# A four-layer graph network on one core: setup blocks reordered, parameters laid out by the host, running sums split into tiles

**Profiler page.** How to read it: one execution, slowest core, us unless ns; L and a number is a source line. 1 busy time by engine, 2 the same in 40 slices (tenths; PEclk the granted TensorE clock), 3 DMA queues, 4 the chain that set the end, 5 groups by cost and what they waited for, 6 DMA issues and landing times. The chain is left out here.

```text
span 3549.8 us, 51087 instructions
## 1 busy us (share of the span) xinstructions
PE 2851.2 (80%) x15142; PEld 2011.8 (57%) x15142; DVE 2295.6 (65%) x6279; ACT 2177.6 (61%) x4818; POOL 2050.9 (58%) x1911
## 2 busy tenths in 40 slices
PE   0298868899976867878788999999767649999897
PEld 0176645778855555555566766666545524444465
DVE  2767746556678687776886767767786522333488
ACT  0177658767644656656577777767766414444596
POOL 0178867758664665655647868787855747270000
PEclk9999989999988888988899999999988769999999
DMA  3175487667665212212126646566656754462398
GB/s 106 54 212 161 126 251 226 178 182 220 190 191 163 83 58 77 71 51 75 50 73 186 205 146 193 164 185 190 176 168 185 214 147 152 132 198 83 123 330 279
DMA packets 674259, 555.10 MB, mean 156 GB/s; under 512 B 60591, under 2 KB 550534, under 8 KB 673841
## 3 DMA queue, kind: packets, MB, share of 16 engines
q1 hardware_dynamic: 625988, 469.12, 43.5%
q0 software_dynamic: 48000, 82.71, 8.9%
HBM read 327.63 MB, written 233.32 MB: 158 GB/s over the span
## 5 line engine op out<-in xcount | busy, mean ns | idle before, releaser
L1055 POOL DMA_INDIRECT arena<-mpn_table,idx x400 | 431.2, 1078 | 116.4 <-issue 110.6
L1042 ACT ACTIVATE dense_x<-dense_rows,dense_shift,dense_rstd 128x128 f32<-128x128 f32 x880 | 360.1, 484 | 41.2 <-DVE dense_shift L1035 40.7
L650 PE MATMUL bank<-ident,arena 128*128 128x128 f32 x1700 | 266.4, 295 | 129.5 <-DMA arena<-mpn_table,idx 43.1
L1763 DVE TENSOR_TENSOR arena<-arena 128x512 f32<-128x512 f32 x350 | 285.6, 823 | 104.5 <-ACT arena L1578 66.9
L650 PEld LDWEIGHTS bank<-ident,arena 128*128 128x128 f32 x1700 | 211.2, 152 | 201.6 <-issue 128.0
L1572 ACT COPY arena<-bank 128x512 f32<-128x512 f32 x375 | 211.8, 582 | 151.8 <-PE bank L650 83.0
L1768 DVE TENSOR_TENSOR_SCAN arena<-arena 128x512 f32<-128x512 f32 x192 | 272.2, 1418 | 37.9 <-ACT arena L1578 19.9
L2265 ACT ACTIVATE hidden<-bank,bn 128x512 f32<-128x512 f32 x196 | 152.1, 776 | 210.5 <-PE bank L675 202.8
L662 PE MATMUL bank<-bias,ones_bf 128*128 128x512 bf16 (+1 forms) x519 | 205.6, 396 | 93.1 <-ACT dense_cols L1578 23.2
L2282 DVE BATCH_NORM_STATS2 ystat<-bank 128x6 f32<-128x512 f32 x98 | 68.3, 697 | 324.3 <-PE bank L675 324.3
L1055 POOL DMA_INDIRECT arena<-gcn_table,idx x200 | 191.9, 959 | 98.4 <-issue 65.7
(11 more groups left out here) (299 smaller groups left out, 7925.9 us busy)
## 6 DMA issues: line engine op xcount, KB each, us to landing
arena<-keep_row SPq DMA_DIRECT2D x225, 256.0 KB, 4.5
gcn_table<-arena SPq DMA_DIRECT2D x150, 256.0 KB, 3.5
mpn_table<-arena SPq DMA_DIRECT2D x150, 256.0 KB, 3.1
arena<-gcn_table SPq DMA_DIRECT2D x125, 256.0 KB, 4.0
arena<-mpn_table SPq DMA_DIRECT2D x100, 256.0 KB, 3.7
dense_rows<-in_x SPq DMA_DIRECT2D x97, 256.0 KB, 3.6
x_nodes<-dense_x SPq DMA_DIRECT2D x97, 256.0 KB, 3.9
z_nodes<-dense_hidden SPq DMA_DIRECT2D x97, 256.0 KB, 3.5
```

What stands on the lines that cost most here:

```text
L650: ins = nc.tensor.transpose(bank[:, j * P:(j + 1) * P], src[0:P, j, :], ident[0:P, 0:P])
L1042: ins = nc.scalar.activation(to[0:P, j, :], rows_[0:P, j, :], ACTF.Identity, bias=shift[:, j:j + 1], scale=rstd[:, j:j + 1])
L1055: return nc.gpsimd.indirect_dma_start(out=to, out_offset=None, in_=frm, in_offset=bass.IndirectOffsetOnAxis(ap=index, axis=0))
L1763: return nc.vector.tensor_tensor(out_, in0, in1, op)
```

**Starting point.**

| What | Before |
| --- | --- |
| median time, three runs | 3557.48 us |
| time of the profiled execution | 3551.47 us |
| span of its profile | 3549.8 us |
| TensorE busy in the span | 2851.2 us, 80% |
| VectorE, ScalarE, GpSimd busy | 2295.6, 2177.6, 2050.9 us |
| TensorE busy from 0 to 60 us | 2.06 us |
| TensorE busy from 60 to 141.5 us | 0 us |
| edge attribute copy, 6250 KB | issued at 58.89 us, 22.3 us to landing |
| first DMA issue of the tile loads | 60.20 us |
| parameter loads, issues on SyncE's queue | one every 0.47 us or so (5.27, 5.74, 6.20, 6.67 us) |
| mean granted clock of TensorE | 0.927 |

**Task.**

```python
# L0, GCN with self loops, three layers W0, W1, W2
m = (h @ W)[src] * (dinv[src] * dinv[dst])[:, None];  h = segment_sum(m, dst) + b   # relu between, result + x
# L1, GAT with self loops, 4 heads of 64
h = (x @ W).reshape(n, 4, 64)
e = leaky_relu((h * att_src).sum(-1)[src] + (h * att_dst).sum(-1)[dst], 0.2)
alpha = softmax of e over the edges of each dst
out = relu(segment_sum(h[src] * alpha, dst) + bias) @ fc_w + fc_b
# L2, message passing, 4 rounds
state = relu(x @ Wi + bi)
message = relu(state @ Wm[r] + bm[r]);  aggregated = segment_sum(message[src], dst)
state = state + relu(aggregated @ Wu[r] + bu[r])
# L3, GIN with edge attributes
z = (1 + eps) * h + segment_sum(relu(h[src] + edge_attr), dst)
out = relu(batchnorm(relu(batchnorm(z @ W1, g1, b1)) @ W2, g2, b2)) + h
```

**Patch.** The edges are loaded first over SyncE's queue; the parameters come as fewer, larger transfers over ScalarE's queue, four of them laid out by the host, and are waited for only in the third block, where the arithmetic on them now stands (its own lines are unchanged, and cut below). The writes of the pads move into the first block. The copy of the edge attributes moves from the second block into the third, behind the tile loads. The two scans over one line become four scans over tiles of 100 x 128 (count, product, and both backwards); the last column of each is brought to one partition by TensorE, scanned there as carries of 100 elements, and brought back. The round trips of these lines through DRAM are gone, except the write of `keep_row`. Nothing changes in the layers.

```diff
         loads.append((V2[:, :, :], a["L3_gnn_W2"].rearrange("(c i) o -> i c o", c=2)))
 
-        for c in range(2):
-            for h in range(HEADS):
-                at = HID * h + HC * c
...
-        column(cb[:, c_b1:c_b1 + 1], a["L0_gnn_b1"])
+        loads.append((Wg[:, :, :], a["gat_w"].rearrange("i (c o) -> i c o", c=2)))
+        loads.append((fcw[:, :, :], a["gat_fc"].rearrange("i (c o) -> i c o", c=2)))
+        loads.append((cb[:, :], a["columns"][:, 0:16]))
+        loads.append((bn[:, :], a["columns"][:, 16:32]))
+        row(rows[:, :, :].rearrange("p r d -> p (r d)"), a["row_bias"])
         row(rowb0[:, :], a["L0_gnn_b0"])
         row(rowb1[:, :], a["L0_gnn_b1"])
-        row(rows[:, row_b2, :], a["L0_gnn_b2"])
-        row(rows[:, slot_fc, :], a["L1_gnn_fc_b"])
-        row(rows[:, row_bi, :], a["L2_gnn_bi"])
-        for r in range(ROUNDS):
-            column(cb[:, c_bm + r:c_bm + r + 1], a["L2_gnn_bm"][r])
-            column(cb[:, c_bu + r:c_bu + r + 1], a["L2_gnn_bu"][r])
-            row(rows[:, row_bu + r, :], a["L2_gnn_bu"][r])
         row(eps1[:, :], a["L3_gnn_eps"])
 
         def tick(eng, name="pool_tick"):
...
+        flag = kept_tmp("flag", [1, 1], I32)
+        loads.append((wraw[:, :], a["L1_gnn_W"]))
+        row(attb[:, 0, :], a["L1_gnn_att_src"].rearrange("h f -> (h f)"))
+        row(attb[:, 1, :], a["L1_gnn_att_dst"].rearrange("h f -> (h f)"))
+
...
             with nc.Block() as block:
                 @block.sync
                 def _(sp):
-                    with nc.allow_non_contiguous_dma(reason="bias columns"):
+                    sp.dma_start(dA[:, :], a["dst"].rearrange("(p w) -> p w", w=EW)).then_inc(S("tiles_in"), 16)
+                    with nc.allow_non_contiguous_dma(reason="first destination of each row"):
+                        sp.dma_start(dN[0:EQ - 1, :], a["dst"][EW:E].rearrange("(p w) -> p w", w=EW)[:, 0:1]).then_inc(S("tiles_in"), 16)
+                    sp.dma_start(sA[:, :], a["src"].rearrange("(p w) -> p w", w=EW)).then_inc(S("tiles_in"), 16)
+                    sp.wait_ge(S("iotas"), S.at("iotas", 1))
+                    sp.dma_start(sorted_dst[E:EP + 128].rearrange("(o w) -> o w", o=1), pad_d[:, :]).then_inc(S("pads"), 16)
+                    sp.dma_start(sorted_src[E:EP + 128].rearrange("(o w) -> o w", o=1), pad_z[:, :]).then_inc(S("pads"), 16)
+                    sp.wait_ge(S("tiles_in"), S.at("tiles_in", 48))
+                    sp.wait_ge(S("pads"), S.at("pads", 32))
+
+                @block.scalar
+                def _(act):
+                    with nc.allow_non_contiguous_dma(reason="weights"):
                         for dst, src in loads:
-                            sp.dma_start(dst, src).then_inc(S("weights"), 16)
-                    sp.wait_ge(S("weights"), S.at("weights", 16 * len(loads)))
+                            nc.scalar.dma_start(dst, src).then_inc(S("weights"), 16)
 
...
-                    nc.gpsimd.iota(pad_d[:, :], [[1, PADS]], base=N + E, channel_multiplier=0).then_inc(S("iotas"), 1)
-                    nc.gpsimd.memset(pad_z[:, :], 0)
+                    nc.gpsimd.iota(pad_d[:, :], [[1, PADS]], base=N + E, channel_multiplier=0)
+                    nc.gpsimd.memset(pad_z[:, :], 0).then_inc(S("iotas"), 1)
...
-                    dve.wait_ge(S("weights"), S.at("weights", 16 * len(loads)))
-
-                    for i in range(2):
-                        ch.after(nc.vector.tensor_tensor(attp[:, i, :], wraw[:, :], attb[:, i, :], ALU.mult))
-                    ch.after(nc.vector.tensor_reduce(att4[:, 0:2, :].rearrange("p i h -> p (i h)"),
...
-
-                    dve.wait_ge(S("cum_p"), S.at("cum_p", 1))
-                    ch.after(nc.vector.tensor_tensor(cb[:, c_bm:c_bm + ROUNDS], cb[:, c_bm:c_bm + ROUNDS],
-                                                     pMisc[:, 0:ROUNDS], ALU.add))
-
...
                                                      dA[0:EQ - 1, EW - 1:EW], ALU.is_lt))
-                    nc.vector.tensor_reduce(violc[:, :], viol[:, :], AX.X, ALU.add).then_inc(S("violc"), 1)
-                    dve.wait_ge(S("viol_p"), S.at("viol_p", 1))
+                    nc.vector.tensor_reduce(violc[:, :], viol[:, :], AX.X, ALU.add).then_inc(S("index_ready"), 1)
+                    dve.wait_ge(S("index_p"), S.at("index_p", 1))
...
                 def _(sp):
-                    sp.dma_start(sorted_dst[E:EP + 128].rearrange("(o w) -> o w", o=1), pad_d[:,
-                                 :]).then_inc(S("pads"), 16)
-                    sp.dma_start(sorted_src[E:EP + 128].rearrange("(o w) -> o w", o=1), pad_z[:,
-                                 :]).then_inc(S("pads"), 16)
-                    sp.dma_start(attr_slots[E:EP, :], a["edge_attr_128"][0:EP - E, :]).then_inc(S("pads"), 16)
-                    sp.wait_ge(S("pads"), S.at("pads", 48))
                     unsorted = sp.value_load(flag[0:1, 0:1], min_val=0, max_val=E)
                     with sp.If(unsorted == 0):
                         for to, frm in ((sorted_dst, dA), (sorted_src, sA)):
                             sp.dma_start(to[0:E].rearrange("(p w) -> p w", w=EW), frm[:, :]).then_inc(S("copied"), 16)
                         sp.wait_ge(S("copied"), S.at("copied", 32))
-                        sp.dma_start(attr_slots[0:E, :], a["edge_attr_128"]).then_inc(S("attr_in"), 16)
 
 
...
-            one1 = tmp("one1", [1, 1])
+            keep_on = tmp("keep_on", [ET, 128])
+            run = tmp("run", [ET, 4, 128])
+            ends, carry = tmp("ends", [1, 4, ET]), tmp("carry", [1, 2, ET + 1])
+            carry_c = tmp("carry_c", [ET, 2])
...
                     sp.wait_ge(S("keep_ok"), S.at("keep_ok", 1))
                     sp.dma_start(as_tiles(keep_row), flags[:, 3, :]).then_inc(S("rows_io"), 16)
-                    sp.wait_ge(S("rows_io"), S.at("rows_io", 16))
-                    sp.dma_start(keep1[:, 0:EP], keep_row.rearrange("(o w) -> o w", o=1)).then_inc(S("rows_io"), 16)
-                    sp.wait_ge(S("rows_io"), S.at("rows_io", 32))
-                    sp.nop().then_inc(S("keep1_in"), 1)
-                    sp.wait_ge(S("count_ok"), S.at("count_ok", 1))
-                    sp.dma_start(count_row.rearrange("(o w) -> o w", o=1), count1[:, :]).then_inc(S("rows_io"), 16)
-                    sp.wait_ge(S("rows_io"), S.at("rows_io", 48))
-                    sp.dma_start(flags[:, 5, :], as_tiles(count_row)).then_inc(S("rows_io"), 16)
-                    sp.wait_ge(S("rows_io"), S.at("rows_io", 64))
-                    sp.wait_ge(S("way_ok"), S.at("way_ok", 1))
-                    sp.dma_start(way_row.rearrange("(o w) -> o w", o=1), way1[:, :]).then_inc(S("rows_io"), 16)
-                    sp.wait_ge(S("rows_io"), S.at("rows_io", 80))
-                    sp.dma_start(flags[:, 6, :], as_tiles(way_row)).then_inc(S("rows_io"), 16)
                     sp.wait_ge(S("none_ok"), S.at("none_ok", 1))
                     sp.dma_start(node_slot.rearrange("(p w) c -> p w c", p=NP_), none[:, :, :]).then_inc(S("none_out"), 16)
-                    sp.wait_ge(S("rows_io"), S.at("rows_io", 96))
+                    sp.dma_start(attr_slots[E:EP, :], a["edge_attr_128"][0:EP - E, :]).then_inc(S("pads"), 16)
+                    unsorted = sp.value_load(flag[0:1, 0:1], min_val=0, max_val=E)
+                    with sp.If(unsorted == 0):
+                        sp.dma_start(attr_slots[0:E, :], a["edge_attr_128"]).then_inc(S("attr_in"), 16)
+                    sp.wait_ge(S("rows_io"), S.at("rows_io", 16))
+                    sp.wait_ge(S("pads"), S.at("pads", 16))
                     sp.wait_ge(S("none_out"), S.at("none_out", 16))
 
                 @block.gpsimd
@@ -574,8 +506,7 @@
                 def _(dve):
                     ch = Chain(dve, "dve_setup")
                     nc.vector.memset(pT[0:1, 0:1], -1).then_inc(S("first_prev"), 1)
-                    nc.vector.memset(one1[:, :], 1.0)
-                    ch.after(nc.vector.memset(keep1[:, EP:EP + 1], 0.0))
+                    ch.after(nc.vector.memset(carry[:, :, :], 0.0))
                     ch.after(nc.vector.memset(none[:, :, :], -1.0))
                     nc.vector.memset(none[:, :, 1], 1.0).then_inc(S("none_ok"), 1)
                     dve.wait_ge(S("slot_iotas"), S.at("slot_iotas", 1))
@@ -585,6 +516,13 @@
                     dve.wait_ge(S("tiles_in"), S.at("tiles_in", 96))
                     nc.vector.tensor_tensor(flags[:, 3, :], dT[:, :], pT[:, :],
                                             ALU.is_equal).then_inc(S("keep_ok"), 1)
+                    dve.wait_ge(S("keep_ok"), S.at("keep_ok", 1))
+                    ch.after(nc.vector.tensor_tensor(keep_on[:, :], dT[:, :], nT[:, :], ALU.is_equal))
+                    one_b = onesc[0:ET, 0:1].to_broadcast([ET, 128])
+                    nc.vector.tensor_tensor_scan(run[:, 0, :], flags[:, 3, :], one_b, 0.0, ALU.mult, ALU.add)
```

(147 more changed lines are left out.)

34 lines of the change are left out of this document (4 added, 30 removed).

**After the run.** The kernel now needs 3.0% less time.

The changed kernel takes 3451.09 us (median of four runs, 3445.29 to 3457.48) against 3559.18 us for the kernel before (median of four runs, the three above and one more). The ratio is 0.9702, with a 95% interval of 0.9682 to 0.9722: faster by about 108 us, between 99 and 113 us by the interval. The profiled execution took 3454.86 us, its span is 3453.2 us.

A forecast was written before the change was run, and what follows sets the result against it. The prediction took the setup chain before the first dense matmul at 156.94 us as wholly on the path. Its new steps sum to 56 us, so 157 - 56 = 101 us off 3557 gives 3456 us, range 3435 to 3480.

The forecast's parts named there:

- first block, set by 19 issues on ScalarE: Start of setup, edges loaded first: about 10 us, from 19 parameter issues on ScalarE spaced about 0.47 us.
- second block, index writes: Setup after the first block: copying sorted indices, without pads or their wait, costs about 5 us, reaching 15 us.
- tile loads: Setup after the index copy: six tile loads cost about 6 us, not a 20.22 us wait, reaching 21 us.
- masks, scans, carries, two trips over TensorE: Setup after the tile loads: short scans with masks, casts, TensorE trips and carries cost 8 us, reaching 29 us.
- transposes and columns: Setup after the scans: transposes and columns add 4 us.
- parameter arithmetic, moved: Setup behind transposes and columns: the arithmetic is only moved and costs the same 15.7 us, reaching 49 us.
- last comparisons: End of setup before the first matmul: they take about 7 us as before, reaching 56 us.
- The scans: Setup running sums: scans of 128 elements in 100 partitions take a few tenths of a microsecond each, against 26.81 and 26.79.
- The attribute copy: Setup: issued about 24 us in, it lands inside the chain without holding up the first loads of x.
- The way to no gain: Layers: earlier start lowers clock from 0.97 to 0.86, costing 95 us, kernel about 3551 us; thought unlikely.

**Why the prediction was right, and what it had wrong.**

**The main cause.** Nothing of the layers ran before the setup was over, so the whole setup was on the path; its end moved from 156.97 to 54.35 us, 102.6 of the 108 us measured. The layers lasted 3392.8 us before and 3398.9 after. Over half of the 102.6 us are the running sums: with the two scans over one line of 12800 elements and their trips through DRAM put back, the layers began 58.0 us later and the kernel took 3511.86 us; with the tiled scans alone in the old kernel they began 58.4 us earlier and it took 3495.69 us, 0.984 of before. The old parameter loads, put back, cost 23.3 us, the attribute copy ahead of the tile loads 19.2 us. Together that is 100.5 us. No run tried what the 2.1 us left are; the pads' writes, which took from 51.93 to 56.28 us before and now run in the first block, may be among them.

**The sum.** The forecast was a start of the layers at 56 us, 101 us of gain, and 3456 us; measured were 54.35 us and 3451 us. (3557 less 101 is 3456: the lower time of the profiled run, which the forecast names, is not in that figure.) Term by term:

| Term | forecast, us | measured, us | from the timeline of after |
| --- | --- | --- | --- |
| first block, set by 19 issues on ScalarE | 10 | 11.5 | to the first index write at 11.53 |
| second block, index writes | 5 | 6.8 | 11.53 to 18.36 |
| tile loads | 6 | 4.0 | 18.36 to 22.39 |
| masks, scans, carries, two trips over TensorE | 8 | 5.65 | 22.39 to 28.04 |
| transposes and columns | 4 | 3.7 | 28.04 to 31.75 |
| parameter arithmetic, moved | 15.7 | 15.6 | 31.75 to 47.39 |
| last comparisons | 7 | 7.0 | 47.39 to 54.35 |

The first two terms were too low, by 3.3 us: the first index write came 1.3 us after ScalarE's last issue had ended, and the parameters are still landing during the index writes. The next two were too high, by 4.3 us. That these misses cancel to within 2 us is luck. Terms taken over unchanged from rows of before (the last three) were right to 0.3 us.

**The scans.** Their cost was read as 2.1 ns an element along one partition, so that 128 elements should take a few tenths of a microsecond however many partitions work. Measured: 0.40 to 0.42 us each for 100 x 128, about 0.27 us of it elements at that rate. The carries cost two scans of 0.35 and 0.33 us and two short trips over TensorE. The page "DVE: opcode table, instruction layouts, handler registers and perf-mode slots" of the Trainium skill says in its section on datapath and trigger behaviour that this scan runs at half throughput. The rows agree: 26.81 us for 12800 elements is 2.1 ns each, while a plain two-input operation on one partition took 2.70 us for 2450, 1.1 ns each.

**The attribute copy.** That it would land inside the chain and not delay the first loads of x was right: issued at 27.24 us (3 us later than forecast), with 22.2 us to landing, it ended at 49.4, and the first matmul on x came 2.7 us after its load was issued, as before (2.8 us). The forecast also took the 20.22 us as a wait behind the copy, and on one queue that is so: with the copy issued ahead of the tile loads on SyncE's queue, no packet but the copy's moved from 18.5 to 39 us, and the layers began at 73.55 us. But the place in the queue is not the whole of it. With the copy on ScalarE's queue and the index writes on SyncE's, 35 of the writes' 260 packets passed in 16.5 us beside the copy's packets of 50 KB, the writes ended at about 37.4 us, when the copy landed, and the layers began at 73.28 us. What pays is when the copy runs: under arithmetic that needs no transfers.

**The clock.** The way to no gain was that layers starting early would run at 0.86 where they had 0.97, for 95 us. They did not: the first 843 us of the layers had 0.97 and the next 1000 us 0.86, before and after, and the clock of stretches of 40 us fell from 1.00 to 0.73 at 1000 us before, and from 1.00 to 0.78 at 897 us after. In eight kernels whose layers begin anywhere between 54 and 157 us they lasted 3388.7 to 3399.8 us, with no order by the start: 3399.8 and 3388.7 came from starts at 72.07 and 73.55. This scatter of 11 us is also why the 108 us measured and the 102.6 us of the timelines can't be told apart.

**What to carry to other kernels.**

Ahead of a barrier that all the main work waits for, every microsecond was worth one here, however idle the engines: look at the timeline of the setup, not at the busy shares. A running sum along one partition is paid by its length; cut into tiles of 100 partitions by 128, with carries over the tile ends, the stretch went from 64.0 to 5.65 us with the masks and transfers around it. Count the issues that stand before a barrier, because 42 more on an otherwise idle engine cost 17.7 us, and start a large copy only when nothing small is needed until it lands: another queue did not save the small transfers from it.

**What the runs showed of the hardware.**

- Two writes of 48.8 KB took from 11.55 us to the end of their block at 37.43 us while a copy of 6250 KB from DRAM to DRAM, issued 0.08 us before them on another queue, was under way; beside the last parameters alone the block took 6.8 us, and with free DMA engines 4.1 us. I had expected them to come early. The copy moved in packets of 50 KB, the writes in packets of 0.4 KB, and from 18.5 to 35 us only 35 of the small ones passed.
- On one queue nothing small passed at all: with the copy issued first, the tile loads' packets came only after 39 us, though the first was issued at 19.92 us.
- An issuing engine holds a barrier by issuing alone: 0.48 us for each transfer on ScalarE, 0.47 us on SyncE, and 42 issues more on ScalarE moved the next block by 20.4 us. On ScalarE the issue itself took 0.45 us for 0.5 KB and for 448 KB, at most 0.54 among the 19 parameter loads, and 0.60 us for the copy of 6250 KB.
